# Chunk-wise waits in the late products, b2 as a VectorE operand, and four more warm-up matmuls in a two-layer conditioned residual kernel

### Which function is being tuned?

```python
# layer 0: a base matrix plus a rank-8 matrix that depends on the batch
ae = layernorm(cond, ln_g, ln_b)
h = gelu(ae @ w1 + b1)                 # exact gelu
xw = h @ w2 + b2                       # 8192 numbers per batch
x_a, x_b = split(xw)                   # each reshaped to 512 x 8
layer = base_layer + einsum('bdr,bkr->bdk', x_a, x_b)
x = x + (x + einsum('btc,bco->bto', x, layer))
# layer 1: columns of a weight, scaled in and out per batch
ys = cond / sqrt(512)
d = rsqrt(einsum('bi,io->bo', ys*ys, weight*weight) + 1e-8)
x = x + einsum('bsi,io->bso', x * ys, weight) * d
```

### Which lines change?

Three parts.

1. `late_base` waits for the chunks of its right factor one at a time, in front of each chunk of its first tile.
2. b2 no longer goes through TensorE. The host lays each of its 16 rows out 8 times, so that it has 128 rows (256 KB, in place of 32 KB). It is loaded to `q_sum` after the w2 units, and VectorE adds it when it moves `acc2` to `ab`. The matmul of `sel2` and `b2s`, and the two GpSimd selections that make `sel2`, are removed. Unit 0 now opens the accumulation (`start=u == 0`). The thresholds on `acc2_steps` fall by one, since the b2 matmul no longer counts.
3. The second group of warm-up matmuls grows from 3 to 5, the third from 4 to 6.

```diff
-        b2s = base[0:16, 1, 3, :]
+        b2s = q_sum[:].rearrange("p k n -> p (k n)")
-        sel2 = dib[0:16, 0:2].rearrange("p k c -> p (k c)")
@@ load_w2, load_x
-                    sp.wait_ge(acc2_steps, 1 + unit - STREAMS + 1)
+                    sp.wait_ge(acc2_steps, unit - STREAMS + 1)
-                    sp.wait_ge(acc2_steps, 1 + UNITS - 1)
+                    sp.wait_ge(acc2_steps, UNITS - 1)
@@ sync
-            sp.dma_start(b2s, b2q).then_inc(b2_loaded, 16)
             for unit in range(UNITS):
                 load_w2(unit)
+            sp.dma_start(b2s, b2q).then_inc(b2_loaded, 16)
             sp.wait_ge(w0_lo, KC)
             sp.dma_start(w0nat, w0n).then_inc(w0n_loaded, 16)
@@ gpsimd
-            nc.gpsimd.affine_select(out=sel2, in_=ones[0:16, :], compare_op=ALU.is_ge, fill=0.0, base=0,
-                                    pattern=[[1, P]], channel_multiplier=-8).then_inc(pool_step, 1)
-            pool.wait_ge(pool_step, 5)
-            nc.gpsimd.affine_select(out=sel2, in_=sel2, compare_op=ALU.is_ge, fill=0.0, base=7,
-                                    pattern=[[-1, P]], channel_multiplier=8).then_inc(consts_ready, 1)
-            pool.wait_ge(consts_ready, 4)
+            pool.wait_ge(consts_ready, 3)
@@ vector
-            dve.wait_ge(consts_ready, 4)
+            dve.wait_ge(consts_ready, 3)
...
-            dve.wait_ge(acc2_steps, UNITS + 1)
-            nc.vector.tensor_copy(ab, acc2[:]).then_inc(ab_ready, 1)
+            dve.wait_ge(b2_loaded, 16)
+            dve.wait_ge(acc2_steps, UNITS)
+            nc.vector.tensor_tensor(ab, acc2[:], b2s, ALU.add).then_inc(ab_ready, 1)
@@ tensor
-            warm_up(3)
+            warm_up(5)
             pe.wait_ge(sum_done, 2)
...
-            warm_up(4)
+            warm_up(6)
@@ w2_unit
-                                            start=False, stop=True, skip_group_check=True)
+                                            start=u == 0, stop=True, skip_group_check=True)
@@ late_base
-                if cc == 0:
-                    pe.wait_ge(r_lo, b * KC + KC)
                 rank_free(b, cc)
                 cols = slice(cc * P, (cc + 1) * P)
                 for kc in range(KC):
+                    if cc == 0:
+                        pe.wait_ge(r_lo, b * KC + kc + 1)
@@ with_w2, at (1, 0)
-                    pe.wait_ge(b2_loaded, 16)
-                    pe.wait_ge(consts_ready, 4)
-                    nc.tensor.matmul(acc2[:], sel2, b2s, start=True, stop=True,
-                                     skip_group_check=True).then_inc(acc2_steps, 1)
+                    pe.wait_ge(consts_ready, 3)
@@ host
-    b2 = np.ascontiguousarray(a["L0_cond_b2"].reshape(2, D, RANK)[::-1].transpose(0, 2, 1)).reshape(16, D)
+    b2 = a["L0_cond_b2"].reshape(2, D, RANK)[::-1].transpose(0, 2, 1).reshape(16, 1, D)
+    b2 = np.ascontiguousarray(np.broadcast_to(b2, (16, B, D))).reshape(P, D)
```

### Where does the old version spend its time?

One profiled execution on the slowest core, in us unless ns is written; L12 is line 12 of the kernel. 1 busy time (PEld: TensorE's weight loads), 2 busy tenths in 40 slices (PEclk: granted clock), 3 DMA queues, 4 the chain that ended last, 5 costly groups with the idle time before them and its releaser, 6 DMA issues.

```text
span 296.8 us, 3782 instructions
## 1 busy us (share of the span) xinstructions
PE 290.8 (98%) x1394; PEld 228.1 (77%) x1394; DVE 198.8 (67%) x309; ACT 153.7 (52%) x233; POOL 19.0 (6%) x37
## 2 busy tenths in 40 slices
PE   8999999999999999999999999999999998999995
PEld 8774766557688888888888887788888886888884
DVE  4969324155577899994699988746783748843672
ACT  4644131415365457773548865533781745443951
POOL 6000000000042202000202000020000000000000
PEclk9999999999999999999999999999999999999999
DMA  6995989979032511489512499201132493101215
GB/s 182 378 418 183 404 335 369 365 290 337 6 81 83 194 71 71 152 272 363 206 71 111 175 279 420 80 0 71 71 136 78 170 342 129 71 0 73 91 50 212
DMA packets 13297, 54.82 MB, mean 185 GB/s; under 512 B 1616, under 2 KB 1616, under 8 KB 10976
## 3 DMA queue, kind: packets, MB, share of 16 engines
q1 hardware_dynamic: 10256, 43.84, 39.8%
q10 hardware_dynamic: 3024, 10.75, 9.0%
HBM read 37.80 MB, written 16.78 MB: 184 GB/s over the span
## 4 chain that ended last, share of the span: by engine, by line
PE 91%; DVE 5%; ACT 1%; issue 1%; POOL 0%; ACTq 0%; POOLq 0%
PE tile L1182 26%; PE tile L1151 24%; PE tile L997 11%; PE aux L1033 6%; PE acc L965 5%; PE tile L1117 4%; PE tile L980 3%; PE spare L1033 3%; PE acc L1033 3%; PE tile L936 2%; DVE rs L670 2%; DVE rtmp L658 1%; PE aux L1019 1%; DVE rtmp L665 1%; DVE xs L773 1%
## 5 line engine op out<-in xcount | busy, mean ns | idle before, releaser
L1151 PE MATMUL tile<-xs,qs 128*128 128x512 f32 x384 | 90.3, 389 | 0.0
L1151 PEld LDWEIGHTS tile<-xs,qs 128*128 128x128 f32 x384 | 72.1, 188 | 15.0
L1182 PE MATMUL tile<-xs,qs 128*128 128x512 f32 x336 | 77.5, 389 | 0.0
L1182 PEld LDWEIGHTS tile<-xs,qs 128*128 128x128 f32 x336 | 63.1, 188 | 13.1
L773 DVE TENSOR_TENSOR xs<-stream,xs 128x1024 fp32r<-128x1024 f32 x30 | 36.3, 1220 | 12.6 <-ACT xs L434 12.4
L489 ACT ACTIVATE stream<-tile,dts 128x512 f32<-128x512 f32 x32 | 21.8, 688 | 36.4 <-PE tile L1151 36.4
L670 DVE TENSOR_TENSOR rs<-rtmp,rs 128x512 fp32r<-128x512 f32 x32 | 22.0, 688 | 26.7 <-ACT rs L378 26.2
L378 ACT CAST rs<-rtmp 128x512 fp32r<-128x512 f32 x32 | 19.8, 622 | 38.1 <-PE tile L997 25.2
L997 PE MATMUL tile<-rs,w0s 128*128 128x512 f32 x144 | 34.7, 395 | 0.1
L997 PEld LDWEIGHTS tile<-rs,w0s 128*128 128x128 f32 x144 | 26.5, 188 | 10.0 <-issue 4.2
L434 ACT CAST xs<-stream 128x1024 fp32r<-128x1024 f32 x30 | 31.2, 1049 | 3.7 <-ACT stream L489 2.3
(11 more groups left out here) (143 smaller groups left out, 249.1 us busy)
## 6 DMA issues: line engine op xcount, KB each, us to landing
stream<-in_w2u SPq DMA_DIRECT2D x13, 1024.0 KB, 8.1
stream<-in_xT SPq DMA_DIRECT2D x20, 512.0 KB, 5.5
out<-stream ACTq DMA_DIRECT2D x20, 512.0 KB, 2.6
xr<-in_xT SPq DMA_DIRECT2D x12, 512.0 KB, 5.3
out<-stream SPq DMA_DIRECT2D x11, 512.0 KB, 3.0
xr<-in_w2u SPq DMA_DIRECT2D x3, 1024.0 KB, 6.4
w1s<-in_w1n SPq DMA_DIRECT2D x4, 256.0 KB, 5.2
base<-in_wm SPq DMA_DIRECT2D x1, 1024.0 KB, 8.8
```

Of the source, the lines that this page charges most:

```text
L1151: last = nc.tensor.matmul(tiles[o][:], q_slot(b, cc)[:, u, cols], x_slot(b, (h, cc // 2))[:, v, cc % 2], start=cc == 0 and (u, v) == (0, 0 ...
L1182: last = nc.tensor.matmul(tiles[bank + m][:], q_slot(b, q)[:, u, cols], x_slot(b, x)[:, v, k], start=opens and k == 0 and (u, v) == (0, 0) ...
```

### How fast was the old version?

| what | value |
|---|---|
| median of 3 runs | 297.33 us (297.12 to 297.4) |
| profiled execution, its own time | 298.53 us |
| its span, first to last instruction | 296.8 us |
| TensorE busy | 290.8 us (98%) |
| VectorE busy | 198.8 us (67%) |
| ScalarE busy | 153.7 us (52%) |
| GpSimd busy | 19.0 us (6%) |
| memory traffic | 54.82 MB, 185 GB/s mean |

### Did it help?

Change in run time: -1.3%.

| what | before | after |
|---|---|---|
| median of the runs | 297.37 us (297.12 to 298.69, 4 runs) | 293.8 us (293.57 to 293.89, 4 runs) |
| profiled execution, its own time | 298.53 us | 293.79 us |
| its span | 296.8 us | 292.1 us |

The ratio of the times is 0.987, with a 95% interval of 0.984 to 0.9899. The kernel gained 3.57 us, where 2.3 was forecast. The time lies inside the stated range, near its lower end. The two profiled executions differ by more than the medians: 4.7 us. Why they do is the main thing to learn here.

The account below looks back on a forecast made before the run. TensorE was taken to bound the kernel, with 91% of the span on its chain. The terms -2.26 (waits), -1.05 (b2) and +0.97 (warm-ups) sum to -2.34 us, so 297.33 becomes 295.0 us, range 293.3 to 296.4.

Parts of the forecast that it names:

- The chunk-wise waits: Late products of batches 5 and 7: TensorE's loss before them should all go, 1.14 + 1.12 = 2.26 us gained.
- The cover of the fourth chunk: Late product of batch 5: fourth low part of the right factor is there 1.3 us before TensorE needs it.
- the stretched first group: First 12 matmuls of batch 5's late product took 3.06 us against 2.72; the 0.34 might return at a later chunk.
- the forecast's two values for this term: Gain at the late products: lower end 0.80 us at each place, idle time alone; upper end 2.26 us for both.
- b2: Its matmul on TensorE's chain, removed: 1.05 us gained, at least 0.85 if a 0.2 us step passes to unit 0.
- The warm-ups: Kernel start: 8 added records cost 1.95 us, half paid back by a clock rise staying near 10.0; loss 0.97 us.
- the forecast's own sign of being wrong: First product's weight loads near 300 ns beyond about 1 us, warm-ups speeding up, or TensorE idling at batches 5 and 7's first block products.
- The clock rises earlier: Longer warm-up stretches bring the rise to the third group, near 7.05 us: sum -3.9, time 293.4 us; chance 0.25.
- The clock waits for dense work: Clock rises some 2.1 us after the first product begins, at 12.0: full 1.95 loss, time 296.0 us; chance 0.22.
- the third rival: Late products gain only 0.80 us each, or a new wait for a tile copy: -1.6, time 295.7 us; chance 0.06.
- the last two: Same: rise after 13.5 us, about 296.9 us, chance 0.07. Slower: rise past 15.9 us, 297.9 us, chance 0.03.
- The offset: Median of the runs lies 1.20 us below the profiled time, carried along as a constant into the forecast of 295.0 us.

Follow-up runs that it names:

- The last experiment: Changed kernel, but each late product waits for three chunks of its right factor at once, then for the fourth: median 294.56 us, 0.54 above the changed kernel beside it.
- the two later comparisons: Changed kernel rerun unedited beside the kernel before, on two chips: medians 294.05 against 296.84 us, and 294.02 against 297.05 us.

### Why the prediction came out as it did

**The chunk-wise waits** gave what was worked out from the chain: 1.14 and 1.12 us, both gone in the changed kernel and in the kernel with this edit alone (2.1 us by the runs). The cover of the fourth chunk was as read. That such satisfied waits cost nothing held. The last experiment makes the stretched first group (3.06 before, 2.97 there) plain: it is part of the stop, and it goes when the stop goes. So the upper end of the forecast's two values for this term was the right one.

**b2** gave 1.05 us on the chain, and 0.8 to 1.1 by the runs. Nothing of it passed to unit 0. The load behind the w2 units, the addition of 0.69 us and the shorter GpSimd program cost nothing that the chain shows.

**The warm-ups** are the step that was mis-sized. The prediction took 8 x 0.243 us at the low rate and one moment for the rise, 10.0, for a loss of 0.97. That moment was read from one execution. In the 13 profiled executions with warm-ups the high rate begins anywhere from about 4 to a little over 10 us, and in the one without at 12. By the forecast's own sign of being wrong, that the warm-ups themselves speed up, this step failed: they did, at 4.4 us, and the first product started at 7.13 where 9.9 was forecast. For an early rise the added records take 0.111 each, and part of these 0.89 us lies under the wait for the first operands, which came at about 7 us in the kernel with b2 alone. Measured was 0.2 us slower (warm-ups alone, early group; and 0.23 in the changed kernel with and without them), and 0.7 in the late group. So the sum with the measured terms is -2.26 - 1.05 + 0.2 = -3.1 us for an early rise. The result was -3.57. The interval of its ratio, 0.984 to 0.9899, stands for 3.0 to 4.8 us, so -3.1 lies in it, and the other 0.5 us are within the scatter: in the two later comparisons the changed kernel came out 296.84 - 294.05 = 2.8 and 297.05 - 294.02 = 3.0 us faster. That the total fell inside the range is partly luck. The range was drawn wide enough to hold the case of an early rise, which the main account did not rest on.

**The rivals.** "The clock rises earlier" had the time (293.4) nearly right and the reason wrong. It put the rise down to the longer run of warm-ups, and to the start of the third group. The rise was early in the changed kernel's profile, but so it was in two kernels with the old warm-ups, and it fell before the first added one ran. "The clock waits for dense work" is refuted by these too. The late gain was not smaller, so the third rival is out, and the last two needed a rise later than any profile with warm-ups showed. The Trainium skill (TensorE: Matmul & The Clock Gate, "What's actually happening") says that the point varies from run to run. The runs bear this out: the same kernel rose at 10.0 and at 8.7, and the changed one at 4.4, 5.8 and 7.1. The prediction named it as something that one profile could not show, and then used one value. That the point stays where it is when warm-ups are added, as the prediction took from that section, was not put to the test: a point that moves by microseconds from run to run hides it.

**The offset.** The 1.20 us between the profiled execution and the median was treated as what the profiler adds. The profiler adds nothing of that size: the profiled execution of the changed kernel took 293.79, in the middle of its runs. By the groups above it was the difference between a late and an early rise.

**What stays open.** The share of late rises. The kernel before had 20 of 30, 2 of 9 and 5 of 14 runs in its upper group on three chips. The changed kernel had none near 295.8 in 14 runs. Ten of them were on the second and the third of these chips; which chip the first four were on is not recorded. On the first chip the kernel with b2 alone still had 8 of 12, the one with the warm-ups alone 4 or 5 of 12, and the one with the chunk-wise waits alone 2 of 7. Whether something in the changed kernel makes late rises rarer, or whether the first chip makes them more frequent (the condition vector came later there, and TensorE stood idle in front of the first sum), was not told apart. The changed kernel with 6, 3 and 4 warm-ups was as fast (293.82 against 294.05), so no version that beats it clearly was found.

### What carries over to other kernels?

When a wait is for the last of several pieces, and the consumer works through them one by one, waiting piece by piece wins the whole stall plus the restart of the engine, as long as the last piece comes before its turn. A profile is one execution: before the start of a kernel is priced from it, compare its own time with the runs, and if they differ by more than the scatter, find out which part of the trace varies. Enough warm-up to keep TensorE busy from the first moment is worth over a microsecond here (293.82 against 295.26), and more than that showed no gain.

### What did the runs show of the hardware?

The column of the granted clock read 1.00 in the first microseconds of all profiles, while the same warm-up matmul took 0.243 us and later 0.111, and its weight load 333 and later 192 ns. The durations of a repeated instruction told the level, the column did not.

The moment of the rise differed between executions of one kernel by 1.3 us (8.7 and 10.0 for the kernel before) and by 2.7 us (4.4 and 7.1 for the changed one). The runs of the kernel before fell into two groups 1.6 us apart.

A stop of 0.10 us on TensorE cost 0.35 us, since the first group of matmuls behind it took 0.25 us longer.
